# Expert weights of a fused cross-attention and expert FFN kernel: the down matrix loaded earlier, scaled by one factor, normed by GpSimd and split by TensorE and ScalarE

## What was changed

- The down matrix is loaded right after the first batch and the norm weights, ahead of `wv`, the second batch, the keys and the query weights; the latter get a semaphore of their own.
- GpSimd multiplies the down matrix by the norm weights, in four pieces. VectorE takes the largest value of each piece in slots 1 and 3 of iteration 0, and one scale serves the whole matrix in place of one per row. The 32 row scalings by ScalarE are gone.
- The scale sits in a scaled identity, so TensorE turns the matrix by real fp32 matmuls. It then subtracts the high part in the same bank (an fp16 matmul with minus the identity), and ScalarE copies out the low part. Before, VectorE made the low part.
- This work is at slots 8, 11 and 13 of iteration 0 for two, two and four of the eight quarter steps. Before it was spread from slot 13 of iteration 0 to slot 4 of iteration 1. The up matrix is split from slot 2 of iteration 1 on, in place of slot 5.
- The last elementwise step of the up scale (`ident_up`) is GpSimd's.
- One gelu covers both experts' tiles of a pair (512 columns), in place of two of 256.

The diff, without the declarations of semaphores and scratch tiles:

```diff
@@ -57,9 +57,9 @@
...
     UP_LAG = 3
-    UP_FROM = 5
+    UP_FROM = 2
     TURNED = 6
-    LOW_DOWN = {(0, 13): 0, (0, 14): 1, (0, 15): 2, (1, 0): 3, (1, 1): 4, (1, 2): 5, (1, 3): 6, (1, 4): 7}
+    DOWN_AT = {8: (0, 2), 11: (2, 4), 13: (4, 8)}
     HOT_AT = (6, 8, 9, 10, 11, 12, 13, 14)
...
@@ -93,7 +93,7 @@
...
         wv = sb("wv", [P, ND, D])
-        gelu_scale = sb("gelu_scale", [P, NE])
+        gelu_scale = sb("gelu_scale", [P, 1])
         s_scale = sb("s_scale", [P, 1])
...
@@ -348,16 +350,21 @@
...
             sp.dma_start(ctx_in[:], ctx[0].rearrange("(t p) d -> p t d", p=P)).then_inc(ctx_loaded, 16)
+            weight(norm_row, norm_w.partition_broadcast(P), norm_loaded)
+            def expert_piece(w, src, semaphores, i):
+                weight(w[:, chunk(i)], src.rearrange("(p j) d -> p j d", j=NE)[:, chunk(i)], semaphores[i])
+            for i in range(NCHUNK):
+                expert_piece(down_in, expert_down, down_loaded, i)
             weight(wv[:], halves(attn_wv), wv_loaded)
-            weight(norm_row, norm_w.partition_broadcast(P), norm_loaded)
+            load_x(1)
             kv = ffn_keys.rearrange("(g h) k s c -> (h k) s g c", h=2)
...
                 weight(keys_in[:, s], kv[:, s], keys_loaded)
-            weight(ffn_wq_in, ffn_wq.rearrange("(g p) d -> p g d", p=P), keys_loaded)
-            load_x(1)
-            for w, src, semaphores in ((down_in, expert_down, down_loaded), (up_in, expert_up, up_loaded)):
-                for i in range(NCHUNK):
-                    weight(w[:, chunk(i)], src.rearrange("(p j) d -> p j d", j=NE)[:, chunk(i)], semaphores[i])
+            weight(ffn_wq_in, ffn_wq.rearrange("(g p) d -> p g d", p=P), wq_loaded)
+            for i in range(NCHUNK):
+                expert_piece(up_in, expert_up, up_loaded, i)
...
@@ -400,11 +407,22 @@
...
             nc.gpsimd.memset(newton[:], 0.0).then_inc(consts, 1)
+            pool.wait_ge(norm_loaded, 16)
+            for i in range(NCHUNK):
+                pool.wait_ge(down_loaded[i], 16)
+                nc.gpsimd.tensor_tensor(
+                    down_in[:, chunk(i)], down_in[:, chunk(i)],
+                    norm_row.unsqueeze(1).to_broadcast([P, NE // NCHUNK, D]), ALU.mult).then_inc(down_normed, 1)
             rmax = bass.bass_isa.ReduceOp.max
+            pool.wait_ge(down_max_ready, 1)
+            nc.gpsimd.partition_all_reduce(down_exp, down_max, P, rmax).then_inc(down_max_shared, 1)
             pool.wait_ge(key_max_ready, 1)
             nc.gpsimd.partition_all_reduce(key_scale, key_max, P, rmax).then_inc(key_max_shared, 1)
-            pool.wait_ge(experts_max_ready, 1)
-            nc.gpsimd.partition_all_reduce(all_max, up_max, P, rmax).then_inc(experts_max_shared, 1)
+            pool.wait_ge(up_max_ready, 1)
+            nc.gpsimd.partition_all_reduce(up_exp, up_max, P, rmax).then_inc(up_max_shared, 1)
+            pool.wait_ge(up_scale_ready, 1)
+            nc.gpsimd.tensor_tensor(ident_up, ident[:], up_scale.to_broadcast([P, P]),
+                                    ALU.mult).then_inc(ident_up_ready, 1)
...
@@ -436,14 +454,11 @@
...
                         act.wait_ge(h_filled, n + 1)
-                        for e in range(2):
-                            tile = h_ps[n % HBUF][:, e * NTOK : (e + 1) * NTOK]
-                            g = nc.scalar.activation(tile, tile, ACT.Gelu,
-                                                     scale=gelu_scale[:, 2 * k + e : 2 * k + e + 1])
-                        g.then_inc(gelu_ready, 1)
+                        tile = h_ps[n % HBUF][:]
+                        nc.scalar.activation(tile, tile, ACT.Gelu, scale=gelu_scale[:, 0:1]).then_inc(gelu_ready, 1)
                     if lagged(stages, k, LOW_LAG) and n % 2 == 0:
                         low_part(n - LOW_LAG)
-                    if "front" in stages and k == 9:
+                    if "front" in stages and k == (9 if it else 7):
                         act.wait_ge(front_filled, it * FILLS + 8)
...
@@ -521,26 +536,22 @@
...
                                                          ACT.Copy, scale=norm_col[:, a : a + 1]).then_inc(keys_raw_ready, 1)
-                            act.wait_ge(key_scale_ready, 1)
-                            nc.scalar.activation(keys_q[:, 0], keys_raw, ACT.Copy,
-                                                 scale=key_scale).then_inc(keys_hi_ready, 1)
-                        if it == 0 and k == 10:
-                            for q in range(2):
-                                scale_down(q)
                         if 10 <= k < 14:
...
                             copy(sims[:, i // 2, (i % 2) * BANK : (i % 2 + 1) * BANK], f_ps[i % 2][:])
-                            if it == 0 and i == 0:
-                                scale_down(2)
-                            if it == 0 and i == 3:
-                                for q in range(6):
-                                    high_down(q)
-                                    scale_down(q + 3)
-                    if it == 1 and k in (1, 2):
-                        high_down(k + 5)
+                    if it == 0 and k in DOWN_AT:
+                        for q in range(*DOWN_AT[k]):
+                            high_down(2 * q)
+                            high_down(2 * q + 1)
+                            if q == 0:
+                                act.wait_ge(key_scale_ready, 1)
+                                nc.scalar.activation(keys_q[:, 0], keys_raw, ACT.Copy,
+                                                     scale=key_scale).then_inc(keys_hi_ready, 1)
+                            low_down(2 * q)
+                            low_down(2 * q + 1)
                     if lagged(stages, k, 1) and k < S_AT[0]:
...
@@ -553,22 +564,20 @@
...
-            def scale_down(q):
-                if q >= NE // 4:
-                    return
-                act.wait_ge(row_scale_ready, 1)
-                for j in range(4 * q, 4 * q + 4):
-                    nc.scalar.activation(down_in[:, j, :], down_in[:, j, :], ACT.Copy,
-                                         scale=row_max[:, j : j + 1]).then_inc(down_scaled, 1)
-            def high_down(q):
-                for a in range(ND):
-                    g = q * ND + a
-                    act.wait_ge(down_turned, g + 1)
-                    nc.scalar.activation(down_t[:, 0, a, q * BANK : (q + 1) * BANK], down_bank(g)[:], ACT.Copy,
-                                         scale=norm_scale[:, a : a + 1]).then_inc(down_hi_ready, 1)
+            def down_cols(g):
+                return g % ND, slice(g // ND * BANK, (g // ND + 1) * BANK)
+            def high_down(g):
+                act.wait_ge(down_turned, g + 1)
+                a, cols = down_cols(g)
+                nc.scalar.activation(down_t[:, 0, a, cols], down_bank(g)[:], ACT.Copy).then_inc(down_hi_ready, 1)
+            def low_down(g):
+                act.wait_ge(down_left, g + 1)
+                a, cols = down_cols(g)
+                nc.scalar.activation(down_t[:, 1, a, cols], down_bank(g)[:], ACT.Copy).then_inc(down_lo_ready, 1)
...
@@ -591,54 +600,41 @@
...
-                down_largest(0)
                 dve.wait_ge(keys_raw_ready, 2 * ND)
...
                                         apply_absolute_value=True).then_inc(key_max_ready, 1)
-                down_largest(1)
-                down_largest(2)
+                down_scales()
                 dve.wait_ge(key_max_shared, 1)
...
                 dve.sem_inc(key_scale_ready, 1)
-                down_largest(3)
-                down_scales()
+                up_largest(0)
                 dve.wait_ge(keys_hi_ready, 1)
...
                                                ALU.subtract).then_inc(keys_q_ready, 1)
-                up_largest(0)
-                up_largest(1)
...
-                dve.wait_ge(down_loaded[i], 16)
-                st.add(nc.vector.tensor_reduce(row_max[:, chunk(i)], down_in[:, chunk(i)], X, ALU.max,
+                dve.wait_ge(down_normed, i + 1)
+                st.add(nc.vector.tensor_reduce(down_parts[:, i : i + 1], flat(down_in[:, chunk(i)]), X, ALU.max,
                                                apply_absolute_value=True))
-            def norm_scales():
-                dve.wait_ge(norm_loaded, 16)
-                dve.wait_ge(norm_turned, 1)
-                st.link(nc.vector.tensor_reduce(norm_exp, norm_row, X, ALU.max, apply_absolute_value=True))
-                st.link(ts(norm_exp, norm_exp, 1e-30, None, ALU.max))
-                power_of_two(norm_exp, norm_exp, st)
-                st.link(ts(norm_exp, norm_exp, 2.0, None, ALU.mult))
-                inverse(norm_scale[:, 0:1], norm_exp, st)
-                st.link(ts(norm_scale, norm_col, norm_scale[:, 0:1], None, ALU.mult))
+                if i == NCHUNK - 1:
+                    st.met()
+                    st.link(nc.vector.tensor_reduce(down_max, down_parts, X, ALU.max))
+                    dve.sem_inc(down_max_ready, 1)
...
```

(125 more changed lines are left out.)

## The computation

```python
x = x + xattn(layernorm(x), ctx, ctx, w_q, w_k, w_v)      # causal softmax attention
z = layernorm(x)
xn = rmsnorm(z) * norm_w
q = xn @ ffn_w_q.T                                         # (b, t, 8 heads, 2, 128)
s1, i1 = top_k(q[..., 0, :] . keys[:, :, 0, :], 8)         # 64 keys per head and side
s2, i2 = top_k(q[..., 1, :] . keys[:, :, 1, :], 8)
fs, pk = top_k(s1[:, None] + s2[None, :], 8)               # 64 sums, 8 kept
fi = (i1 * 64 + i2)[pk]
hidden = gelu(xn . expert_down[fi]) * relu(fs)
x = x + sum(hidden * expert_up[fi])
```

## Where the time went without the edit

| what | value |
|---|---|
| time, median of 3 | 1182.24 us (1181.6 to 1185.63) |
| profiled execution: time, span | 1181.84 us, 1180.0 us |
| PE busy / DVE busy / ACT busy / POOL busy | 1103.4 / 1049.6 / 778.3 / 3.6 us |
| mean granted TensorE clock | 0.981 |
| chain that ended last, by engine | PE 71%, DVE 17%, ACT 7%, issue 5% |
| window 0 to 20 us: PE, DVE, ACT busy | 5.54, 3.70, 2.37 us |
| window 20 to 40 us | 16.64, 2.82, 5.44 us |
| window 100 to 120 us | 13.58, 15.79, 8.04 us |
| window 120 to 140 us | 20.00, 18.27, 18.41 us |
| window 200 to 267 us | 66.61, 63.77, 46.43 us |

### One profiled run, no edit

The page is one execution under the profiler, slowest core; times in us unless marked ns, Lnnn a source line. Parts: engine busy times, 40 slices in busy tenths (PEclk is TensorE's granted clock), DMA queues, the critical chain, the costliest instruction groups (busy, mean ns, idle before and its releaser), DMA issues.

```text
span 1180.0 us, 38601 instructions
## 1 busy us (share of the span) xinstructions
PE 1103.4 (94%) x15866; PEld 899.4 (76%) x15866; DVE 1049.6 (89%) x4001; ACT 778.3 (66%) x1545; POOL 3.6 (0%) x19
## 2 busy tenths in 40 slices
PE   4456989999999999999999999999999999998998
PEld 3434577888888787878888887878888887876887
DVE  1698999999999999999999999999999999999833
ACT  1273867766676767677667767677667767675754
POOL 0000000000000000000000000000000000000000
PEclk9868999999999999999999999999999999999999
DMA  9300000000000000000000000000000000000000
GB/s 329 121 1 19 3 19 3 20 12 11 20 2 29 2 28 3 20 12 19 12 2 29 3 29 3 29 3 20 11 3 28 3 19 3 10 3 10 3 11 10
DMA packets 18464, 26.98 MB, mean 23 GB/s; under 512 B 1008, under 2 KB 17264, under 8 KB 17264
## 3 DMA queue, kind: packets, MB, share of 16 engines
q1 hardware_dynamic: 18288, 24.51, 6.1%
HBM read 20.32 MB, written 4.19 MB: 21 GB/s over the span
## 4 chain that ended last, share of the span: by engine, by line
PE 71%; DVE 17%; ACT 7%; issue 5%; POOL 0%; DVEq 0%; POOLq 0%; ACTq 0%
PE bank L1073 23%; PE bank L1054 15%; PE bank L1105 8%; PE bank L1056 7%; PE bank L1188 6%; DVE top_at L733 2%; PE bank L1172 2%; PE bank L1145 2%; DVE hot_a L827 2%; PE bank L1079 2%; DVE bank L848 2%; PE bank L1152 2%; PE bank L1126 2%; DVE hot_j L759 1%; ACT L503 1%
## 5 line engine op out<-in xcount | busy, mean ns | idle before, releaser
L1073 PE MATMUL bank<-z,down_t 128*128 128x256 f16 x3072 | 379.3, 273 | 5.5 <-ACT w_lo L431 4.5
L1054 PE MATMUL bank<-up,w_hi 128*128 128x256 f16 x2048 | 349.5, 273 | 6.3 <-DVEq L878 5.9
L1073 PEld LDWEIGHTS bank<-z,down_t 128*128 128x128 f16 x3072 | 293.6, 98 | 61.1 <-ACT w_lo L431 12.8
L441 ACT ACTIVATE bank<-bank,gelu_scale 128x256 f32<-128x256 f32 x512 | 208.2, 444 | 188.7 <-PE bank L1073 181.3
L1056 PE MATMUL bank<-up,w_lo 128*128 128x256 f16 x1024 | 279.4, 273 | 0.0
L1054 PEld LDWEIGHTS bank<-up,w_hi 128*128 128x128 f16 x2048 | 198.9, 98 | 48.1 <-issue 11.6
L480 ACT ACTIVATE s_all<-bank,s_scale 128x512 f32<-128x512 f32 x256 | 162.2, 686 | 69.6 <-PE bank L1105 69.6
L848 DVE TENSOR_TENSOR bank<-bank,s_all 128x512 f32<-128x512 f32 x256 | 177.6, 694 | 15.5 <-ACT bank L441 10.2
L424 ACT ACTIVATE w_hi<-bank 128x512 f16<-128x512 f32 x256 | 154.6, 604 | 39.8 <-DVE bank L848 39.5
L827 DVE TENSOR_TENSOR hot_a<-codes_t,col 128x2048 f16<-128x2048 f16 x128 | 155.5, 1215 | 3.2 <-PE bank L1105 2.0
L1105 PEld LDWEIGHTS bank<-hot_b,hot_a 64*128 64x128 f16 x8192 | 110.8, 93 | 29.6 <-issue 27.5
(11 more groups left out here) (132 smaller groups left out, 1068.5 us busy)
## 6 DMA issues: line engine op xcount, KB each, us to landing
x_in<-in_x SPq DMA_DIRECT2D x16, 256.0 KB, 2.8
q_t<-in_ctx SPq DMA_DIRECT2D x16, 256.0 KB, 2.9
s_all<-in_L_ffn_expert_down SPq DMA_DIRECT2D x4, 1024.0 KB, 11.7
s_all<-in_L_ffn_expert_up SPq DMA_DIRECT2D x4, 1024.0 KB, 19.8
out_dram<-x SPq DMA_DIRECT2D x16, 256.0 KB, 2.2
up<-in_L_ffn_w_q SPq DMA_DIRECT2D x1, 2048.0 KB, 14.2
up<-in_L_ffn_keys SPq DMA_DIRECT2D x2, 256.0 KB, 7.5
up<-in_L_xattn_w_q SPq DMA_DIRECT2D x1, 256.0 KB, 2.7
```

Source lines behind the costliest of these rows:

```text
L441: g = nc.scalar.activation(tile, tile, ACT.Gelu, scale=gelu_scale[:, 2 * k + e : 2 * k + e + 1])
L1054: mm(acc[t], w_hi[:, (n - UP_LAG) % WBUF, e, cols], up[:, 2 * j + e, part, :], start=(j == 0 and e == 0 and t == 0 and part == 0), stop=Fa ...
L1073: h = mm(h_ps[n % HBUF][:, e * NTOK : (e + 1) * NTOK], down_t[:, gp, a, j * P : (j + 1) * P], z16[:, (it + 1) % 3, zp, a, :], start=(e == ...
```

## Forecast, written ahead of the run

VectorE was taken to bound the start from about 44 us, TensorE from about 165 us. Gains of 3 us to batch 1's score maximum, 1 to 2 later in iteration 1 and 1 to 2 from gelu: about 6, so 1176.5 us (1169 to 1184).

## On the chip

Change in run time: -1.6%.

The kernel after takes 1161.05 us (median of 4, 1160.68 to 1161.45), against 1181.92 us before in the same job: a ratio of 0.9841, with a 95% interval of 0.9815 to 0.9867. That is 20.9 us, and the change was forecast to bring 6. The kernel before is less even than the one after: of its 25 times in the three jobs 14 lie near 1181.5 us, its trace among them, and 9 near 1176.5 us, against which the gain would be some 15.5 us. What parts the two groups was not found out.

A forecast was written before the change was run, and what follows sets the result against it.

The forecast's parts named there:

- What bounds the start: Between 60 and 100 us: VectorE full, busy 19.26 and 19.18 of 20 us; low parts (11.2) and row maxima (9.0) leave.
- GpSimd's product: Start: four pieces in some 37 us before their maximum is used near 50 us; hidden up to 9 us a piece.
- The step that failed first: Down matrix work in iteration 0: eight steps on TensorE and ScalarE, 3 to 5 us each, 24 to 40 us in all.
- those 20 us are not the gain: Start: the 11.2 and 9.0 us off VectorE would not be won, since TensorE and ScalarE take over the path.
- the last four: The last four down matrix steps, in a row before batch 1's attention, were to take 12 to 20 us.
- batch 1's score maximum: Iteration 1: was to come near 98 us, against 101.17 us before, giving 3 us of the sum.
- TensorE and ScalarE would take over the path: Start: with VectorE relieved, these two engines were to set the length through the eight steps of 3 to 5 us.
- The low price: Down matrix steps: eight fp32 instructions took 3.79 us at the low clock, so a step's products cost about 3.8 us cold.
- The keys were forecast: Iteration 0: the keys were to come 5 to 7 us earlier.
- early split of the up matrix: Iteration 1: was to delay batch 1's attention output a little.
- The remainder of the iteration: Iteration 1 after batch 1's score maximum: VectorE's work of some 36 us, hardly changed; 1 to 2 us won.
- The term that was mis-sized: Steady state and tail: the shorter gelu chain was to win 1 to 2 us.

## Looking back

### Why the prediction was wrong

The forecast was 1176.5 us (1169 to 1184) and the kernel takes 1161.05 us: the direction was right, the size was less than a third of what came.

**The main cause.** VectorE set the length of iterations 0 and 1, and the change took about 20 us of work off its path. With the low parts of the down matrix alone put back on VectorE, the kernel takes 1170.62 us, 9.6 us of the 20.9. With its four maxima alone put behind the attention of batch 0, it takes 1166.26 us, 5.2 us. The remaining part is ScalarE's: with two gelus per pair in place of one the kernel takes 1166.38 us, 5.3 us. The three come to 20.1 us; each was undone alone, and in the traces the first two put back 9.5 and 6.0 us before batch 2's score maximum, together more than the 14.2 us gained there, so they overlap a little. The early load of the down matrix goes with the maxima: with it alone undone, the kernel takes 1162.9 to 1170.5 us. The change also moved the second of the up matrix's four maxima (2.28 us each) from ahead of batch 0's key scores to behind them; no run puts that back alone, and it may be part of how the keys came earlier.

**What bounds the start.** That VectorE is full there and that low parts and maxima leave its path was right, and so were their sizes, 11.2 and 9.0 us. GpSimd's product was forecast to stay hidden up to 9 us a piece: a piece takes 4.50 us, all four run from 11.92 to 29.80 us, and the last maximum ends at 35.5 us, before the attention output needs VectorE at 37.54 us. The Trainium skill, GPSIMD Engine Reference, section 3.1, has 4497 ns for a two-input fp32 add of 2048 elements against 2293 ns on VectorE; by that, the trace agrees for the multiply (4501 ns). No run here has it on VectorE.

**The step that failed first: what the new work costs TensorE and ScalarE.** The prediction said that "those 20 us are not the gain", since one quarter step (the fp32 products, their eviction, the subtraction and the handover) would take 3 to 5 us and the last four 12 to 20 us in a row, and it put batch 1's score maximum at 98 us, 3 us earlier. A step takes 2.86 us, the last four 11.4 us, and the maximum comes at 88.99 us, 12.2 us earlier. The range went from products at the full clock (3 us) to products at the low clock (5 us), and the sum stood in its middle. Six steps lie between the keys and that maximum. If all else there is as measured, 98 us asks for about 4.3 us a step (an estimate: 9.0 us late, less the 0.6 us by which the keys came sooner than the forecast's middle, over six steps, on top of 2.86).

What decided it is the clock: the products of the first step took 3.79 us at 50 us, at a granted clock of 0.50, and those of each of the last six 1.80 us at 1.00. In the kernel before the clock was 0.76 and 0.67 from 60 to 100 us, a stretch in which TensorE worked 11 of 20 us. The change gives it 17.63 and 17.09 of 20 us, and the clock is 1.00. The transposes of the down matrix became real products at the same time, and no run tells the two reasons apart. With the low parts back on VectorE, real products kept, TensorE worked 17.22 and 11.85 us and the clock was 0.85 and 0.83.

That TensorE and ScalarE would take over the path was right only by a hair: VectorE waits 0.37 us for TensorE before batch 1's maximum, so the two arrive there almost together. The forecast had TensorE some 9 us later.

The low price itself held. The forecast took 3.79 us "at the low clock" from batch 0's query product in the kernel before. The profile shows a granted clock of 1.00 there (20 to 28 us), but the duration is the low clock's: in the kernel after the same product takes 3.79 us at a granted clock of 0.50, and 2.01 us for batch 1 at 1.00.

The keys were forecast 5 to 7 us earlier. The low half of the normalised tokens, the last thing that the scores of batch 0 wait for, starts at 58.89 us against 65.47: 6.6 us, right.

**Iteration 1.** The early split of the up matrix was said to delay batch 1's attention output a little. It does, by 1.9 us. But with the split put back to its old slot alone the kernel takes the same 1161.05 us, since the output's gain returns as a wait for the one-hot product. The remainder of the iteration was said to win 1 to 2 us; from batch 1's score maximum to batch 2's it is 56.4 us against 58.5, so 2.1 us.

**The term that was mis-sized: the gelu.** It was put at 1 to 2 us in the steady state and the tail, and it is 5.3 us. The direction was right, the size not. TensorE ran 66.61 us of a 67 us window, which looked like no room. With one gelu it runs 66.92 us, and 0.31 us in each such window over some 13 windows is 4 us. TensorE's waits for ScalarE's low copy, which frees the bank of the next dense product, are 5.4 us with two gelus and 0.5 us with one. In the kernel before, the single gelu alone measures 4.5 us, the same within its interval, and TensorE's waits for that copy fall from 4.5 to 0.5 us.

The gain was forecast at 6 us, and 20.4 us lie between the two traces, so about 14.5 us were missing: 9.2 before batch 1's score maximum (12.2 us in place of 3), 0.6 from there to batch 2's (2.1 in place of 1.5), and 4.7 behind it, where the gelu works (6.2 in place of 1.5). Of the 9.2 us the step price explains the greater part: at 4 us, the middle of the forecast, six steps would have cost 6.8 us more than they did, and the keys account for 0.6. The prediction did not price the rest of that path item by item, so the last 2 us or so stay open.

### What to carry to other kernels

When work is moved off a full engine to one that is half idle, price it at the clock that the receiving engine will have with the work, and say which one that is. Here the same products took 3.79 us at one clock and 1.80 us at the other, and six such steps stood between the keys and batch 1's scores. A busy share of 99.4% on the engine that sets the time is not "full": multiply the missing share by the span, and see whose wait it is; work shorter by 0.15 us ahead of the copy that frees a bank brought the share to 99.9%. An early load pays when it lets work stand in a wait that is there anyway; ask what the first use of the data can be moved into.

### What the runs showed of the hardware that was not expected

- The same key product of 64 fp32 instructions took 7.11 us in the kernel after and 13.56 us with the loads in the old order. The granted clock during it was 1.00 and 0.50. Before that, from 20 to 40 us, TensorE had worked 17.18 us in the first and 5.93 us in the second, where it had got through more of its list before 20 us and then stood still for 13.07 us, while VectorE waited for GpSimd's pieces. In that execution the slower products behind the wait make 7.8 us of the 7.9 us by which the keys' maximum is late.
- The executions of the kernel with the loads in the old order fall into two kinds about 7.3 us apart, with mean clocks of 0.990 and 0.978. Which kind an execution becomes was not found out.
- GpSimd multiplied 2048 fp32 columns in 4.50 us a piece while VectorE took maxima of the same matrix: the first two in the kernel after, the first three with the loads in the old order. Each took 2.29 us, against 2.28 us before the change without GpSimd's work beside them. VectorE was not slowed by it.
- The granted clock of the profile can read 1.00 where durations are the low clock's: batch 0's query product took 3.79 us with 1.00 shown in the kernel before, and the same 3.79 us with 0.50 shown in the kernel after. The duration of a known instruction is the safer witness.
